# Outer and last attention as pairs inside the head pairs' stream, batch pair by batch pair, with the norms, graph convolution and projections as side tasks

## The chip, the cores and the metric

One Trainium2 chip, one of its cores. Times are device microseconds of one launch. Five engines run at once, each through its own list of instructions, and wait for each other on semaphores: TensorE (PE: matmuls and transposes), VectorE (DVE), ScalarE (ACT: exponentials and copies), GpSimd (POOL: small helpers) and SyncE (SP: it issues the DMAs). Matmuls write into eight PSUM banks of 128x512 fp32 values.

## What is computed

Four graph layers over `x` of 16 batches x 512 nodes x 64 features, each followed by `x = layernorm(x + layer(x))`:

```
L0: v = x with node 0 replaced; 3 times: v = relu([v, adj @ v] @ W1.T + b1) @ W2.T + b2
L1: 8 heads: h = x @ Wh; s = (h @ h.T) * adj; s = -1e16 where s == 0; softmax(s) @ h + bh
    leaky_relu over the 8*128 features, then the same attention once more with W_out (64 wide)
L2: A_hat = D^-1/2 (adj + I) D^-1/2;  (A_hat @ x) @ W_l2.T
L3: h = x @ W; e = leaky_relu(e_src[:, None] + e_dst[None, :], 0.2) * adj; softmax(e) @ h + bias
```

Everything is fp32, and the result is all 16x512x64 values of the last `x`. Nothing in L1 to L3 or in the norms mixes batches.

## The kernel before

`x` lives in SBUF as `X`, four tiles of 128 nodes. The program runs through phases, and one phase has to be over for all 16 batches before the next begins:

1. Loads, transposed adjacency `AT`, layer L0, its norm.
2. The head stream (`heads_pe`, `heads_act`, `heads_dve`, `heads_pool`). A unit of work is a pair: two heads of one batch, 64 pairs (`PAIRS`), and behind them 8 outer pairs (`OPAIRS`: the outer attention of two batches). A pair has 4 steps `t` (128 rows of scores for both heads), and the loop variable `g` counts steps. Each engine's list is written by hand as a software pipeline: in step `g` PE makes the scores of step `g` (L910, L912, L914: high and low halves), and transposes the exponentials of step `g - 2` (L729); the products with the values (L984) follow about 7 steps behind, those with the head weights (L923, L998) 2 and 3 pairs behind. DVE multiplies scores by the adjacency and takes row maxima (L1261), then prepares the exponent (L1312); POOL turns a maximum into a bias (L445 to L450); ACT takes the exponential (L678) and copies transposed tiles out of PSUM (L644).
3. Once per batch (four pairs) the stream also folds the features of the outer attention: twice on PE (L958 for the values, L990 for the scores), with copies through `gT2` and `gTs`.
4. After the stream: norm, graph convolution of L2 (`split_product`, L763 to L765; L1016; L1336), norm, transposes of X (`high_half_x`, `low_half_x`), the last attention (`AttentionPhase`, 16 units of one batch, with its own scores computed as `leaky_relu(es + ed)` by ACT L572 and DVE L1192), norm, and 16 output DMAs. The norms work on chunks of four batches; `take_root` uses the function Sqrt on ACT.

PE waits for its predecessor's maxima before it overwrites a score bank (`h_mx`), for the copies before it overwrites a transpose bank (`h_pt`), and for exponentials two steps old (`h_E`).

Of the kernel before, what the change touches and what calls it, by code (L numbers as in the profile page):

```python
# [5 lines left out]
ALU = mybir.AluOpType  # L6
# [6 lines left out]
P = 128  # L13
B = 16
N = 512
D = 64
# [6 lines left out]
LAG = 3  # L23
LOWEST = -3.0e38
PAIRS = B * HEADS // 2
HSTEPS = PAIRS * T
OPAIRS = B // 2
ALL = PAIRS + OPAIRS
STEPS_ALL = ALL * T
TAIL = 10  # L30
SHRINK = 2.0 ** -40
GROW = 2.0 ** 40

# [6 lines left out]

def exists(index, total):

    return 0 <= index < total if isinstance(index, int) else True


def gnn_stack_program(nc, x, adj, iv, W1, b1, W2, b2, Wh, bh, Wo, bo, W_l2, W_l3, a_l3, bias_l3, out):
    with ExitStack() as ctx:
# [12 lines left out]

        A = sb("A", [P, T, N])
        AT_hi = sb("AT_hi", [P, T, N], F32R)
        AT_lo = sb("AT_lo", [P, T, N], F32R)
        ident = sb("ident", [P, P])
        zeros = sb("zeros", [P, 1])
# [11 lines left out]
        W3_sb = sb("W3_sb", [P, 2, D])  # L77
        W3_hi = sb("W3_hi", [P, 2, D], F32R)
        W3_lo = sb("W3_lo", [P, 2, D], F32R)
        a_src = sb("a_src", [D, 2])  # L80
        a_dst = sb("a_dst", [D, 1])
        a_dst_bc = sb("a_dst_bc", [D, P])
# [17 lines left out]
        newt2 = sb("newt2", [P, GR])  # L100
# [4 lines left out]
        x_st = [x_st_all[:, s, :, :].rearrange("p t (c d) -> p t c d", c=2) for s in range(4)]  # L105
# [8 lines left out]
        pT = pT_all[:, 0, :, :, :]  # L114

        AT = pT[:, 0, :, :]
# [3 lines left out]
        t1, lr = ex[:, 0:2, :], ex[:, 2:4, :]  # L120
        es = sb("es", [P, 2, T, 2])
# [4 lines left out]
        share = sb("share", [P, T, D])  # L126
# [6 lines left out]
        ls = sb("ls", [P, 2, T])  # L133
        rc = sb("rc", [P, 2, T])
        y = sb("y", [P, T, D])
# [13 lines left out]
        with ExitStack() as heads_only:  # L149
            xd = heads_only.enter_context(nc.sbuf_tensor("xd", [P, 2, T, 2, D], F32))  # L150
            rrow = heads_only.enter_context(nc.sbuf_tensor("rrow", [2 * T, 2, P], F32))
            gTs = heads_only.enter_context(nc.sbuf_tensor("gTs", [P, OPAIRS, N], F32))
            gT2 = heads_only.enter_context(nc.sbuf_tensor("gT2", [P, N], F32))
        XT = sb("XT", [P, B * N], F32R)

# [9 lines left out]
        s_ones = sem("s_ones")  # L165
# [8 lines left out]
        s_adb = sem("s_adb")  # L174
# [5 lines left out]
        s_l2_stage = [sem(f"s_l2_stage{s}") for s in range(SLOTS)]  # L180
        s_l2_pe = [sem(f"s_l2_pe{s}") for s in range(SLOTS)]
        s_l2_ev = [sem(f"s_l2_ev{s}") for s in range(SLOTS)]
# [7 lines left out]
        s_xt_st = [sem(f"s_xt_st{j}") for j in range(2)]  # L190
        s_xt_pe = [sem(f"s_xt_pe{j}") for j in range(2)]
        s_xt = [sem(f"s_xt{j}") for j in range(2)]
# [39 lines left out]
        h_gn_pe = sem("h_gn_pe")  # L232
        h_gn = sem("h_gn")
# [9 lines left out]
        s_w3 = sem("s_w3")  # L243
# [6 lines left out]
        s_l2_x = [sem(f"s_l2_x{s}") for s in range(SLOTS)]  # L250
        s_l2_hi = [sem(f"s_l2_hi{s}") for s in range(SLOTS)]
        s_xt_hi = [sem(f"s_xt_hi{j}") for j in range(2)]
        s_at2 = sem("s_at2")

        N_W0, N_WTS = 4 + 4, 9
# [3 lines left out]

        class AttentionPhase:  # L260


            def __init__(self, kind, units, k):
                self.kind, self.units, self.tiles, self.k = kind, units, units * T, k

                self.h_pe = sem(f"{kind}_h_pe")
                self.hf = sem(f"{kind}_hf")
                self.hb = sem(f"{kind}_hb")

                self.mx = sem(f"{kind}_mx")  # L270
                self.neg = sem(f"{kind}_neg")
                self.E = sem(f"{kind}_E")
                self.T = sem(f"{kind}_T")
                self.PT = sem(f"{kind}_PT")

                self.rec = sem(f"{kind}_rec")
                self.AV = sem(f"{kind}_AV")
                self.z = sem(f"{kind}_z")
                self.hn_pe = sem(f"{kind}_hn_pe")
                self.y = sem(f"{kind}_y")  # L280
                self.es_pe = sem(f"{kind}_es_pe")
                self.es = sem(f"{kind}_es")
                self.t1 = sem(f"{kind}_t1")
                self.lr = sem(f"{kind}_lr")

        last = AttentionPhase("last", B, D)

        def iterations(engine, units, body):

            pairs = units // 2  # L290
            for i in (-1, 0, 1):
                body(i, i % 2)
            with engine.Fori(1, pairs // 2 - 1) as r:
                for p in (0, 1):
                    body(2 * r + p, p)
            for i in range(pairs - 2, pairs + 2):
                body(i, i % 2)
# [7 lines left out]
        def batch_of(i, unit_in_pair):  # L305

            carry, u = divmod(unit_in_pair, 2)
            return 2 * (i + carry) + u
# [5 lines left out]
        def _(sp):  # L314
# [25 lines left out]
            for j in range(PAIRS):  # L340
# [4 lines left out]
                if j >= 1:  # L345
                    sp.wait_ge(h_pxn, j)
# [1031 lines left out]
```

## Time and profile before

| | us |
|---|---|
| median of 3 runs (1551.55, 1560.73, 1551.67) | 1551.67 |
| the profiled execution | 1549.62 |
| its span, first to last instruction | 1547.8 |

| engine | busy us | share of the span | instructions |
|---|---|---|---|
| PE | 1402.6 | 91% | 7996 |
| DVE | 1201.7 | 78% | 2770 |
| ACT | 1074.6 | 69% | 2481 |
| POOL | 434.3 | 28% | 1002 |

The profile's forty slices show PE at nine tenths or more in slices 9 to 29 and less behind them. Its granted clock is 9 tenths of full speed or more through the head stream, and between 6 and 8 tenths in the last eight slices. Busy shares are averages over phases with different limits, so the rows below are taken phase by phase. Times that are called spacing are differences between the starts of neighbouring rows: matmul records overlap each other, so their durations can't simply be added.

### The profile page before, as it was taken

The numbers are of one execution on the slowest core, as the hardware profiler recorded it, in microseconds if no ns is written. First come the engines' busy times: TensorE is split into PE (matmuls) and PEld (weight loads), VectorE is DVE, ScalarE is ACT, GpSimd is POOL, SyncE is SP. The second block draws the span as 40 slices with busy tenths as digits, with TensorE's granted clock in tenths as the row PEclk, the third lists the DMA queues.
The fourth block names the chain that finished last, engine by engine and source line by source line (L and its number), as shares of the span: only waits on it lengthen the run. The fifth ranks groups of instructions, "written<-read, shape, count | busy, mean of one in ns | idle before, by whom it ended". The sixth has DMA issues, their size and how long they took to land. (4 is left out here: it accounts for less than half of the span.)

```text
span 1547.8 us, 26838 instructions
## 1 busy us (share of the span) xinstructions
PE 1402.6 (91%) x7996; PEld 826.2 (53%) x7996; DVE 1201.7 (78%) x2770; ACT 1074.6 (69%) x2481; POOL 434.3 (28%) x1002
## 2 busy tenths in 40 slices
PE   6998589999999999999999999999999857699992
PEld 5665345554554555545555545545554426488881
DVE  3325588898888888888888888888888879566767
ACT  3213278888787888887887878878878753587772
POOL 1010043333333333333333333333333313310100
PEclk9999889999999999999999999999999988687786
DMA  8100000000000000000000000000000000000002
GB/s 147 17 1 0 0 10 20 22 19 19 22 15 22 15 22 22 15 22 15 22 22 15 22 21 16 22 15 22 22 15 2 1 1 1 0 1 1 0 1 54
DMA packets 41992, 27.09 MB, mean 18 GB/s; under 512 B 31616, under 2 KB 33152, under 8 KB 41856
## 3 DMA queue, kind: packets, MB, share of 16 engines
q1 hardware_dynamic: 39872, 24.79, 6.1%
q8 instruction: 64, 1.05, 0.3%
q10 hardware_dynamic: 1984, 0.66, 0.2%
q14 instruction: 72, 0.59, 0.1%
HBM read 23.08 MB, written 2.36 MB: 16 GB/s over the span
## 5 line engine op out<-in xcount | busy, mean ns | idle before, releaser
L678 ACT ACTIVATE pr<-ex,ng 128x512 f32<-128x512 f32 x576 | 411.9, 719 | 165.8 <-POOL ng L450 122.3
L1261 DVE CUSTOM_DVE_ANT_0 sc<-bank,A 128x512 f32<-128x512 f32 x576 | 374.2, 687 | 143.4 <-PE bank L914 141.3
L1312 DVE SCALAR_TENSOR_TENSOR ex<-sc 128x512 f32<-128x512 f32 x576 | 372.6, 688 | 0.0
L729 PE MATMUL bank<-ident,pr 128*128 128x128 f32 x2560 | 361.7, 283 | 4.4 <-ACT pT_all L644 2.4
L729 PEld LDWEIGHTS bank<-ident,pr 128*128 128x128 f32 x2560 | 286.2, 144 | 129.5 <-issue 106.7
L644 ACT COPY pT_all<-bank 128x512 f32<-128x512 f32 x576 | 304.6, 581 | 35.8 <-PE bank L729 35.7
L445 POOL TENSOR_SCALAR pb<-mx 128x2 f32<-128x2 f32 x288 | 133.6, 464 | 662.6 <-DVE mx L1261 659.2
L984 PE MATMUL bank<-pT_all,xd 128*64 128x512 f32 x1024 | 262.1, 611 | 0.0
L910 PEld LDWEIGHTS bank<-x_st_all,hr 64*128 64x128 f32 x512 | 48.1, 184 | 210.8 <-issue 164.8
L446 POOL TENSOR_SCALAR pn<-mx 128x2 f32<-128x2 f32 x288 | 146.7, 509 | 0.0
L910 PE MATMUL bank<-x_st_all,hr 64*128 64x512 f32 x512 | 128.8, 499 | 6.6 <-DVE mx L1261 5.1
L678 ACT ACTIVATION_READ_ACCUMULATOR pr<-ex,ng 128x1 f32 x576 | 110.4, 192 | 0.0
L914 PE MATMUL bank<-x_st_all,hr 64*128 64x512 f32 x512 | 102.3, 395 | 0.0
L912 PE MATMUL bank<-x_st_all,hl 64*128 64x512 f32 x512 | 102.2, 395 | 0.0
L984 PEld LDWEIGHTS bank<-pT_all,xd 128*64 128x64 f32 x1024 | 56.4, 135 | 79.4 <-issue 78.4
L450 POOL TENSOR_TENSOR ng<-pb,pn 128x2 f32<-128x2 f32 x288 | 89.2, 310 | 24.0
L998 PE MATMUL bank<-hf,wo_all 128*64 128x512 f32 x256 | 69.0, 616 | 19.7 <-ACT gTs L694 19.7
L1273 DVE SCALAR_TENSOR_TENSOR hf<-hf 128x512 f32<-128x512 f32 x128 | 82.4, 685 | 0.0
L659 ACT ACTIVATE hf<-bank,bh_col 128x512 f32<-128x512 f32 x128 | 81.7, 696 | 0.0
L853 PE MATMUL bank<-hb,pT_all 128*128 128x64 f32 x512 | 77.7, 306 | 0.4 <-ACT pT_all L582 0.4
L763 PE MATMUL bank<-AT_hi,v_hi_all 128*128 128x512 f32 x128 | 53.8, 420 | 25.9 <-POOL v_lo_all L460 18.9
L853 PEld LDWEIGHTS bank<-hb,pT_all 128*128 128x128 f32 x512 | 76.7, 230 | 0.6 <-ACT pT_all L582 0.6
(167 smaller groups left out, 1855.2 us busy)
## 6 DMA issues: line engine op xcount, KB each, us to landing
hb<-rc_rows SPq DMA_DIRECT2D x128, 128.0 KB, 2.8
G<-in_x_dram SPq DMA_DIRECT2D x4, 512.0 KB, 8.8
X<-in_x_dram SPq DMA_DIRECT2D x4, 512.0 KB, 6.7
out_dram<-X SPq DMA_DIRECT2D x16, 128.0 KB, 2.2
A<-in_adj_dram SPq DMA_DIRECT2D x4, 256.0 KB, 4.8
rc_rows<-rrow SPq DMA_DIRECT2D x64, 4.0 KB
v_st_all<-in_L_gnn_Wh_dram ACTq DMA_DIRECT2D x4, 128.0 KB, 5.9
wo_all<-in_L_gnn_W_out_dram SPq DMA_DIRECT2D x1, 256.0 KB, 2.8
```

The costliest lines, as they stand in the source:

```text
L445: pool.tensor_scalar(pb[:, f, :], mx2[:, f, :], 0.0, GROW, ALU.is_equal, ALU.mult).then_inc(h_pb, 1)
L446: pool.tensor_scalar(pn[:, f, :], mx2[:, f, :], -GROW, None, ALU.mult).then_inc(h_pb, 1)
L644: act.copy(pT_all[:, iq % 2, h, :, tq * P:(tq + 1) * P], banks[2 + h][:, :].rearrange("p (m c) -> p m c", m=T)).then_inc(h_pt, 1)
L678: act.activation(pr[:, 2 * f + h, :], ex[:, 2 * f + h, :], ACT.Exp, bias=ng2[:, f, h:h + 1], scale=-GROW, accum_out=h_ls[:, i % 2, h, t:t ...
L729: return pe.transpose(to, of, ident[0:parts, 0:parts])
L853: mm = pe.matmul(banks[6 + slot][:, part * D:(part + 1) * D], pT[:, slot, m, part * P:(part + 1) * P], hb[:, slot, m, 0:D], start=(m == 0) ...
L910: pe.matmul(banks[h][:, :], left_hi[side[h]], xh[bp][side[h], :], start=True, stop=False)
L912: pe.matmul(banks[h][:, :], left_lo[side[h]], xh[bp][side[h], :], start=False, stop=False)
L914: pe.matmul(banks[h][:, :], left_hi[side[h]], xl[bp][side[h], :], start=False, stop=True)\
L984: mm = pe.matmul(banks[4][h * D:(h + 1) * D, :], val, pT_all[:, ia % 2, h, m, :], start=(m == 0), stop=(m == T - 1))
L1261: dve.tensor_tensor_reduce(sc[:, 2 * f + h, :], banks[h][:, :], A[:, t, :], 1.0, LOWEST, ALU.mult, ALU.max, mx2[:, f, h:h + 1]).then_inc(h ...
L1312: dve.scalar_tensor_tensor(out=ex[:, 2 * f + h, :], in0=sc[:, 2 * f + h, :], scalar=0.0, in1=sc[:, 2 * f + h, :], op0=ALU.is_equal, op1=AL ...
```

## The change

There is one stream. The list `ORDER` names what is in each pair slot: `H` a pair of heads, `O` the outer attention of batch pair q, `L` the last attention of batch pair q, `None` nothing. With 8 head pairs a period, O follows four head pairs, one period after the heads it needs, and L ends the period, two periods after. At the end, where the heads have run out, come three empty slots, O of batch pair 7, two empty, L of 6, nine empty, L of 7, and seven more to drain: 94 + 7 slots for 80 real pairs.

Everything that stood between the attentions is now a side task of a slot, for one batch pair at a time, set in tables: `V_TR` (transposes that give the outer attention's values, in place of L958), `PROP` and `PROP_W` (graph convolution), `X_TR`, `EDGE`, `VALUE` (transposed X and the projections of L3), three norms (`LN_...`), and the output DMAs. The norms use new functions: the reciprocal root is `exp(-0.5 * ln(v))` on ACT, and its Newton step is made by POOL. L3's scores become a max of two linear forms: PE makes one as an outer product (`left`, `right`), DVE adds `ed_bc` and `es_col` and takes the max; `ed_bc` is a row written to DRAM and read back to all 128 partitions. The last attention uses the pairs' engines and lines, two batches at a time instead of one. A second, masked copy of the adjacency, `A3`, is made at the start.

```diff
+ORDER = []
+for period in range(OPAIRS):
+    ORDER += [("H", 8 * period + r) for r in range(4)]
+    if period >= 1:
+        ORDER += [("O", period - 1)]
+    ORDER += [("H", 8 * period + r) for r in range(4, 8)]
+    if period >= 2:
+        ORDER += [("L", period - 2)]
+ORDER += [None] * 3 + [("O", 7)] + [None] * 2 + [("L", 6)] + [None] * 9 + [("L", 7)]
...
+def layernorm_steps(layer, q, pair):
+
+    for table, offset in ((LN_SUM, 3), (LN_SQUARE, 4), (LN_VAR, 5), (LN_ROOT, 6), (LN_NEWTON, 7), (LN_NORM, 9)):
+        table.setdefault(T * pair + offset, []).append((layer, q))
...
+    layernorm_steps(0, q, outer + 3)
+    PROP_SPLIT[T * (outer + 3) + 10] = q
+    pair = slot(outer + 6)
+    PROP[T * pair] = q
...
+            def ln_root(k, q):
+
+                r = st_rstd[:, k, :]
+                act.wait_ge(n_ssq[k], q + 1)
+                if q >= 1:
+                    act.wait_ge(n_norm[k], q)
+                act.activation(r, st_ssq[:, k, :], ACT.Ln, bias=eps_c[:, 0:1], scale=1.0 / D).then_inc(n_ln[k], 1)
+                act.wait_ge(n_ln[k], q + 1)
+                act.activation(r, r, ACT.Exp, scale=-0.5).then_inc(n_root[k], 1)
...
+                    if kind(j) == "L":
+                        q = index(j)
+                        if t == 0:
+                            dve.wait_ge(l_bc, 32 * (q + 1))
+                            dve.wait_ge(l_es, q + 1)
```

The order of ACT's list in the head stream before, one pair from its first copy (`bank` to `pT_all`), in rows that repeat from pair to pair (`ex`, `ng`, `pr`: exponent, bias, result; `hf`: head features):

```order
L644 COPY pT_all<-bank 128x4x128 x2
L678 ACTIVATE pr,h_ls<-ex,ng 128x512 x2
L621 CAST hr<-bank 128x512
L635 COPY rrow<-bank 8x128
L644 COPY pT_all<-bank 128x4x128 x2
L678 ACTIVATE pr,h_ls<-ex,ng 128x512 x2
L644 COPY pT_all<-bank 128x4x128 x2
```

The same place of the change, in the slot in which the first norm of batch pair 0 takes its root (`st_rstd`):

```order
L685 COPY pT_all<-bank 128x4x128 x2
L719 ACTIVATE pr,h_ls<-ex,ng 128x512 x2
L645 ACT_TABLE_LOAD
L645 ACTIVATE st_rstd<-st_ssq,eps_c 128x8
L647 ACT_TABLE_LOAD
L647 ACTIVATE st_rstd<-st_rstd 128x8
L685 COPY pT_all<-bank 128x4x128 x2
L700 ACTIVATE hf<-bank,bh_col 128x512 x2
L719 ACTIVATE pr,h_ls<-ex,ng 128x512 x2
```

Two table loads and two small functions stand between the exponential of step t = 2 and the copy of step t = 3. The list has this group 24 times, 48 loads.

PE's list before, the first step of a head pair (`x_st_all`, `hr`, `hl`: the sides of the scores):

```order
L910 MATMUL bank<-x_st_all,hr 128x512 x2
L912 MATMUL bank<-x_st_all,hl 128x512 x2
L914 MATMUL bank<-x_st_all,hr 128x512 x2
L729 MATMUL bank<-ident,pr 128x128 x8
L984 MATMUL bank<-pT_all,xd 64x512 x4
```

The same of the change, in a slot with `PROP_W` (`eT`: the convolution's first product):

```order
L898 MATMUL bank<-x_st_all,hr 128x512 x2
L900 MATMUL bank<-x_st_all,hl 128x512 x2
L902 MATMUL bank<-x_st_all,hr 128x512 x2
L779 MATMUL bank<-ident,pr 128x128 x8
L980 MATMUL bank<-w_bd,eT 128x128 x4
L1027 MATMUL bank<-pT_all,xd 64x512 x4
```

The side task stands between the transposes and the products with the values. And the end of PE's list in the change, from the last product of the graph convolution of batch pair 7:

```order
L980 MATMUL bank<-w_bd,eT 128x128 x4
L779 MATMUL bank<-ident,X 128x128 x4
L996 MATMUL bank<-G,u_st 128x512
L918 MATMUL bank<-u_st,G 128x2 x4
L889 MATMUL bank<-AT 128x512 x2
L1004 MATMUL bank<-w_bd,G 128x128 x4
L889 MATMUL bank<-AT 128x512 x4
L779 MATMUL bank<-ident,pr 128x128 x8
L889 MATMUL bank<-AT 128x512 x2
L779 MATMUL bank<-ident,pr 128x128 x24
L1027 MATMUL bank<-pT_all,G 64x512 x8
L779 MATMUL bank<-ident,z 128x128 x4
```

From the second row on, every row belongs to batch pair 7: no row of another batch pair stands between its links.

## Rows read from the trace of the kernel before

**Rows 1.** Windows: us, busy (x count) per engine, PE clock, DMA share, GB/s
```profile
192.30:1138.30 946.00, 919.51 (x5455) 478.33 (x5455) 810.45 (x1877) 762.69 (x1827) 333.37 (x786) 0.99 0.06 19
1138.30:1265.10 126.80, 112.56 (x685) 59.50 (x683) 105.42 (x241) 94.68 (x224) 39.22 (x97) 1.00 0.01 3
...
1343.80:1521.00 177.20, 166.54 (x1024) 142.00 (x1024) 116.79 (x323) 126.64 (x274) 17.67 (x64) 0.80 0.00 1
1521.00:1547.80 26.80, 0.00 (x0) 0.00 (x0) 21.36 (x42) 6.37 (x9) 0.00 (x0) 0.50 0.36 78
```

**Rows 2.** Windows again: one head pair, from reciprocal to reciprocal on DVE
```profile
1084.28:1098.26 13.98, 13.98 (x85) 7.08 (x84) 12.43 (x30) 11.56 (x29) 5.08 (x12) 1.00 0.07 21
```

**Rows 3.** Timeline of PE, two steps: start, us, operation, [idle before <-releaser]
```profile
1090.35 1.07 PE L923 MATMUL bank<-z,v_st_all 64*128 64x512 f32 x4
...
1092.37 1.08 PE L984 MATMUL bank<-pT_all,xd 128*64 128x512 f32 x4
1093.38 0.50 PE L910 MATMUL bank<-x_st_all,hr 64*128 64x512 f32 x2
...
1094.27 1.09 PE L729 MATMUL bank<-ident,pr 128*128 128x128 f32 x8
1095.29 1.94 PE L984 MATMUL bank<-pT_all,xd 128*64 128x512 f32 x8
1097.16 0.50 PE L910 MATMUL bank<-x_st_all,hr 64*128 64x512 f32 x2
```

**Rows 4.** Timeline of PE: what a batch adds to the head stream
```profile
707.62 1.08 PE L958 MATMUL bank<-fold,gT 128*128 128x64 f32 x8
...
710.39 1.02 PE L990 MATMUL bank<-gT,fold 128*64 128x512 f32 x2
...
718.13 1.08 PE L998 MATMUL bank<-hf,wo_all 128*64 128x512 f32 x4 [1.34 <-ACT gTs L694]
```

**Rows 5.** Timeline of PE: operations that become side tasks
```profile
1238.63 0.60 PE L729 MATMUL bank<-ident,z 128*128 128x128 f32 x4
...
1293.27 0.39 PE L763 MATMUL bank<-AT_hi,v_hi_all 128*128 128x512 f32 x1
1293.50 0.39 PE L764 MATMUL bank<-AT_lo,v_hi_all 128*128 128x512 f32 x1
...
1295.34 3.73 PE L1016 MATMUL bank<-w_bd,sc 128*128 128x128 f32 x32
```

**Rows 6.** Timeline of ACT: steps of the head stream, and a table load
```profile
1092.29 1.05 ACT L644 COPY pT_all<-bank 128x512 f32<-128x512 f32 x2
1093.23 1.27 ACT L659 ACTIVATE hf<-bank,bh_col 128x512 f32<-128x512 f32 x2
1094.38 0.73 ACT L678 ACTIVATE pr<-ex,ng 128x512 f32<-128x512 f32 x1
...
1271.51 1.28 ACT L505 ACT_TABLE_LOAD   x1
1272.80 0.21 ACT L505 ACTIVATE root<-vare 128x16 f32<-128x16 f32 x1
```

**Rows 7.** Timeline of POOL: one small operation in the head stream
```profile
1095.88 0.60 POOL L445 TENSOR_SCALAR pb<-mx 128x2 f32<-128x2 f32 x1 [1.71 <-DVE mx L1261]
```

**Rows 8.** Timeline of DVE: norm and graph convolution
```profile
1265.11 1.22 DVE L1078 TENSOR_REDUCE mean<-X 128x16 f32<-128x1024 f32 x1
...
1300.39 4.21 DVE L1336 SCALAR_TENSOR_TENSOR X<-bank,dinv,X 128x128 f32<-128x128 f32 x16
```

**Rows 9.** Timelines of PE and DVE: the last outer pair, alone
```profile
1247.26 0.50 PE L910 MATMUL bank<-x_st_all 64*128 64x512 f32 x2 [1.32 <-DVE mx L1261]
...
1264.38 0.69 DVE L1306 TENSOR_TENSOR X<-X,hf 128x512 f32<-128x512 f32 x1
```

**Rows 10.** DMA issues: KB each, median us from issue to landing
```profile
hb<-rc_rows SPq DMA_DIRECT2D x128, 128.0 KB, 2.8
out_dram<-X SPq DMA_DIRECT2D x16, 128.0 KB, 2.2
```

More of the change, by code:

```diff
@@ L14 @@
 B = 16
+P = 128
+B = 16
 N = 512
@@ new lines, with slot @@
+TAKEN = set()
+def slot(first):
+    while first in TAKEN:
+        first += 1
+    TAKEN.add(first)
+    return first
+for q in range(OPAIRS):
+    assert slot(AT_PAIR["O", q] + 3) == AT_PAIR["O", q] + 3
+    assert slot(AT_PAIR["L", q] + 3) == AT_PAIR["L", q] + 3
+SIDES, STAGE = {}, {}
+for b in range(1, B):
+    first = AT_PAIR["H", 4 * b]
+    pair = first - 2 if first - 2 not in TAKEN else first - 1
+    assert slot(pair) == pair
+    SIDES[T * pair] = b
+    if b >= 2:
+        STAGE[T * (AT_PAIR["H", 4 * (b - 2) + 3] + 2) + 2] = b
+        assert pair >= AT_PAIR["H", 4 * (b - 2) + 3] + 3
@@ L463, in _ @@
[L463 to L468 removed]
+                if g in STAGE:
+                    stage_batch(STAGE[g])
+                for k, q in LN_NEWTON.get(g, ()):
+                    newton(k, q)
@@ L718, in _ @@
-            for c in range(CHUNKS - 2, CHUNKS):
-                high_half_x(1, c)
-            for b in range(B - 4, B):
-                evacuate_x(1, b)
-            attention(last)
-            layernorm(3)
+            side_high(0)
+            features_high(0)
+            act.wait_ge(s_w3t_pe, 1)
+            act.copy(w3T, banks[4][0:D, 0:P]).then_inc(s_w3t, 1)
+            for t in range(T):
+                act.wait_ge(s_at2, t + 1)
+                act.activation(AT_hi[:, t, :], AT[:, t, :], ACT.Copy, scale=dinv[:, t:t + 1]).then_inc(s_at2_hi, 1)
@@ L1019, in _ @@
-            for s in range(SLOTS):
-                pe.wait_ge(s_l2_ev[s], 2 * (B // 2 // SLOTS))
-            transposed_x(1)
-            attention(last)
+                if t == 3 and kind(j - 2) == "H":
+                    i = index(j - 2)
+                    pe.wait_ge(h_pxn, i + 1)
+                    pe.wait_ge(*reader6)
+                    pe.wait_ge(*reader7)
+                    for h in range(2):
+                        rows = slice(h * D, (h + 1) * D)
+                        pe.matmul(banks[6 + h][:, :], wm_raw[rows, i % 4, h * HID:(h + 1) * HID], pxn[rows, :],
+                                  start=True, stop=True).then_inc(h_Z, 1)
+                    reader6, reader7 = (h_z, 2 * i + 1), (h_z, 2 * i + 2)
@@ L1348, in _ @@
-            dve.wait_ge(s_a1, T)
-            attention(last)
-            dve.wait_ge(last.z, last.units)
-            layernorm(3)
+                if t == 2 and kind(j - 2) == "H":
+                    i = index(j - 2)
+                    dve.wait_ge(h_av, RANK[j - 2] + 1)
+                    dve.wait_ge(h_rcbc, 32 * (i + 1))
+                    if i >= 1:
+                        dve.wait_ge(h_Z, 2 * i)
+                    if any(kind(c) in ("O", "L") for c in range(j - 2)):
+                        dve.wait_ge(o_tr, sum(kind(c) in ("O", "L") for c in range(j - 2)))
+                    dve.tensor_tensor(pxn[:, :], banks[4][:, :], rcbc, ALU.mult).then_inc(h_pxn, 1)
```

1320 lines of the change are left out of this document (640 added, 680 removed).

## The prediction

> **What bounds the kernel now.** I read the table by windows first, then the timelines. The 64 head pairs last from 192.3 to 1138.3 us, 946 us, and PE is busy in 919.5 of them at a clock of 0.99 [rows 1]. In one pair of 13.98 us PE is busy all the time, DVE for 12.43, ACT for 11.56, POOL for 5.08 [rows 2]. So the head stream goes at PE's speed and only less PE work or fewer PE waits make it shorter. Once per batch it has extra: a fold for the values of 1.08 us, a fold for the scores of 1.02, and a wait of 1.34 us for `gTs` [rows 4].
>
> Behind it the reader should see something else. From 1138.3 to the end at 1547.8 are 409.5 us. The eight outer pairs take 126.8, the last attention 177.2 for eight batch pairs, 22.2 each, at a clock of 0.80, and the norm and output at the end 26.8 with no PE instruction at all [rows 1]. What is left of the 409.5, some 79 us, is norms, convolution and transposes. Here engines wait for each other, and this is what the change moves under the head stream.
>
> **The change part by part.** I cost what goes into the stream by PE's time, since PE has no slack there, and then look for what DVE, ACT and POOL add as stalls. The sum is made against the span of 1547.8.
>
> Head pairs: 946 less the fold for the values (15 inside the 946, 1.08 each, 16) and less the wait for `gTs`. That wait comes because the product of the next head pair follows the copy at once. With an O or L between head pairs 4b+3 and 4b+4 the product comes one slot later; this holds for 13 of the 15 batches, 1.34 each, 17. Left: 913.
>
> An O slot costs PE four times the scores (spacing 0.89) and transposes (1.02), the products with values (1.01 + 1.87 + 1.01 over the steps) and the transposes of z (0.60): 12.1 [rows 3, 5]. Seven O are in the stream ahead of the drain: 85. An L slot differs in the scores, four fp32 instructions on 64 rows, which the head weights' product prices at 1.0 (1.07 busy) [rows 3]: 4 x 2.02 + 3.9 + 0.6 = 12.6, six of them: 76. On its own the last attention costs 22.2 a batch pair.
>
> Side tasks on PE for one batch pair: 12 products of the convolution at 0.23 spacing, 2.8; the second product, a quarter of 3.73, 0.93; two groups of four transposes, 1.2; `VALUE` like the second product, 0.93; `EDGE` like the scores' fold, 1.0; its eight tiny products, at most like `VALUE`, 0.9 [rows 4, 5]. Sum 7.8, six times: 47.
>
> Stalls by norms. DVE gets per norm four operations on 512 columns at 0.61 (half of 1.22), and per batch pair the convolution's 4.21/4 = 1.05 and two of 0.6 [rows 8]: at most some 2 us in one slot, and DVE has 1.55 us to spare in each [rows 2]. Local overload is a few tenths; I count 0.2 a norm.
>
> ACT's part is worse. The rows of order show two table loads at each root. A load takes 1.28 and the next function starts 1.29 after it; the small function takes 0.21 [rows 6]. The block is 2 x (1.28 + 0.21) = 3.0. It stands in front of the copy that in the trace begins at 1092.29 [rows 6]. PE overwrites that copy's bank at 1094.27 [rows 3]; the first head's half is done half of 1.05 after its start, 1092.8, so 1.4 are spare. Stall: 3.0 - 1.4 = 1.6 us. The leaky relu, the bias and the exponential behind it are late too, but exponentials have some 2 us before PE transposes them. POOL's Newton step, four operations at 0.2 to 0.6 [rows 7], delays one bias by some 1.5 and stays inside that. So 1.8 a norm, 18 norms ahead of the drain: 32. Bounds: 0, where ACT's spare time swallows it, and 5.5, where the block of 3.0 and a Newton step of 2.5 both land on PE.
>
> The Trainium skill (ScalarE: Activation LUTs, section "Table sets: the hidden batching unit") says that ln and then exp need one load, since one set has both. By that the block would be 1.7 and the stall 0.3, some 27 us less over 18 norms with what it hides in the tail. The order of this program has two loads per root, and the order decides.
>
> Start of the drain: 192.3 + 913 + 85 + 76 + 47 + 32 = 1345.
>
> The drain, link by link, all of it exposed. (a) The last head pair's products queue behind L of batch pair 5; its rest and the folds and copies to the first scores of O7: 17. (b) O7's four steps at 3.5, and alone a pair needs 1264.38 - 1247.26 + 0.69 = 17.8 from its last scores to X [rows 9]; but L6 starts when its `ed_bc` has landed, and its four steps stand in DVE's list ahead of the norm: from O7's first scores to that sum some 43. (c) The norm: 4 x 0.61, a square of 0.6, the block of 3.0, Newton 1.5, handovers: 9.5. (d) Split, convolution, second product, update: 9. (e) The second norm: 9.5. (f) X transposed, `EDGE`, the two forms 1.3, a row to DRAM and back, for which I take 1.3 and 2.8 (128 KB, here it is 256) [rows 10]: 9.5. (g) L7: three steps of 3.2, then 17.8: 27.5. (h) Norm 9.5 and output 2.2. Sum 137. I add 10 since PE is mostly idle here and such stretches of before show a clock of 0.5 to 0.8 [rows 1], at which products take up to twice as long.
>
> Span: 1345 + 147 = 1492. The profiled execution lies 1.8 above its span and the median of the runs 2.05 above that: 1496. I say **1495**, 3.6% less than 1551.67.
>
> What hides what: norms, convolution and projections of DVE and ACT cost nothing in the stream only as long as PE is full. SP's queue: `EDGE`'s four DMAs go ahead of a head pair's reciprocal rows, which have some 8 us until `pxn` needs them; no cost.
>
> **The rivals.**
> *The roots are swallowed.* ACT has 2.4 us to spare in a slot [rows 2], two thirds of the block. For it: a slot later all is recovered. Against: the copy has 1.4. It would give 1495 - 32 = 1463.
>
> *DVE becomes the bound.* 12.43 plus the side tasks: per batch pair 7.3 + 1.05 + 1.8 [rows 8]. If the waits for PE that make up its spare time can't be used, because its maxima wait for scores and PE waits for its maxima, all of that lands on the path: 10.2 x 6 = 61, giving 1556, no change. For it: the outer pairs of before, where PE was busy only 112.56 of 126.8 [rows 1], waited for DVE's maxima (1.32) [rows 9]. Half of it would give 1525.
>
> *The late exponential echoes; slower.* The block delays the features' activation on ACT, DVE waits for that in its list ahead of the next exponents, and ACT waits for those: the 3.0 would be paid twice and Newton's 2.5 once, 8.5 a norm in 18 norms: 1495 + 18 x 6.7 = 1616. It decides above (1567 - 1495)/18 + 1.8 = 5.8 us a norm. Against: each of these has 1 to 3 us of slack in the steady pair, and PE's own stall gives ACT time back.
>
> *A load costs more than its record.* ACT would have to finish the exponential in front (0.73) before it loads: twice 0.7 more a norm, 18 x 1.4 = 25, giving 1520. Against: the row of before has the next function right behind the load [rows 6]. The Trainium skill (ScalarE: Activation LUTs, "What ACT_TABLE_LOAD costs") gives 1.28 us for the load and about 1.38 for a drain; by that each block were 2.8 us longer, and 24 of them give 1562. The trace shows the 1.28 and no drain.
>
> *The drain is longer than its links.* Every link is a handover in an in-order queue, and at half clock throughout it would take 25 more: 1520.
>
> **How the numbers follow.** Chances: main case with its own range 1475 to 1520, 0.47; roots swallowed 0.13; load dearer 0.08; drain longer 0.10; DVE bound, half or all, 0.14; echo, slower, 0.08. The range leaves out most of the echo and the full DVE case above, and below only what beats the swallowed roots: 1455 to 1545. A measurement of this kernel tells about 1% from no change, 1536 to 1567. Faster by more: 0.47 + 0.13 + 0.08 + 0.10 and a fourth of the DVE case, 0.81. Within 1%: 0.10. Slower: 0.09.
>
> **What would show it.** Right: slots of `H` at 14 us spacing without side tasks, PE above 95% busy to about 1345; a PE wait for `pT_all` of 1 to 2 us once a root; L slots near 13 us; the drain 140 to 155 us with PE mostly idle. Wrong: PE waits for `mx` in most slots (DVE bound), waits for `pr` of 3 us and more (echo), a gap between load and function (dear load), or a stream that ends at 1345 and a drain far from 147.

## The result, and the profile after

| | us |
|---|---|
| before, median of 4 runs | 1554.88 |
| changed kernel, median of 4 runs (1537.56 to 1542.01) | 1538.8 |
| ratio, 95% interval | 0.990 (0.986 to 0.994) |
| its profiled execution, and its span | 1542.01, 1540.2 |

The forecast was 1495. The sign was right and the range held the time, but the gain is 1.0% and not 3.6%, and the time is 44 us above the forecast. The profiled execution shows at once where they are. Windows of the changed kernel: stretch, length, then busy time (count) of PE, PEld, DVE, ACT, POOL, PE's granted clock, DMA share, GB/s.

```profile
194.20:1398.00 1203.80, 1129.57 (x6561) 586.45 (x6562) 1026.22 (x2349) 983.13 (x2287) 389.42 (x980) 0.99 0.06 19
1398.00:1540.20 142.20, 86.72 (x362) 46.04 (x361) 62.16 (x127) 68.03 (x132) 12.90 (x50) 0.75 0.05 14
1078.90:1238.80 159.90, 148.79 (x870) 77.11 (x868) 135.55 (x309) 130.56 (x303) 50.23 (x129) 1.00 0.07 20
```

The first row is the stream, the second the drain, the third one full period of ten slots (eight head pairs, O5, L4). The drain takes 142.2 us where 147 were forecast. The stream takes 1203.8 where the forecast has 1345 - 192.3 = 1152.7: all of the miss, and a little more, is there (51.1, less 4.8 that the drain gives back). A period takes 159.9; its forecast was 8 x 913/64 + 12.1 + 12.6 + 7.8 + 3 x 1.8 = 152.

What PE waits for in the stream stands in the view of waits (releaser: us in total, times, longest):

```profile
PE bank L779 <- ACT pT_all L685: 33.9, 20, 2.4
PE bank L898 <- DVE mx L1268: 21.9, 29, 1.5
PE bank L911 <- DVE hl L1193: 9.7, 18, 1.1
PE bank L1044 <- ACT gTs L731: 3.2, 3, 1.2
PE bank L779 <- DVE X L1335: 2.6, 6, 0.4
```

`pT_all` is the wait that was forecast for the table loads, 18 times 1.6 us, 28.8; its sum is nearly that. `mx`, `hl` and X are waits for DVE, 34.2 us together. The head stream of before [rows 1] has 6.6 us of waits for DVE in the same view:

```profile
PE bank L998 <- ACT gTs L694: 19.7, 15, 1.7
PE bank L910 <- DVE mx L1261: 5.1, 7, 1.5
PE bank L910 <- DVE hl L1247: 1.5, 1, 1.5
```

One root, in the slot of an L one period earlier, as ACT and PE show it (timelines: start, us, engine, line, operation, [idle before <-releaser]):

```profile
1058.93 0.19 ACT L719 ACTIVATION_READ_ACCUMULATOR pr<-ex,ng 128x1 f32 x1
1059.14 1.28 ACT L645 ACT_TABLE_LOAD   x1
1060.43 0.30 ACT L645 ACTIVATE st_rstd<-st_ssq,eps_c 128x8 f32<-128x8 f32 x1
1060.75 1.28 ACT L647 ACT_TABLE_LOAD   x1
1062.05 0.21 ACT L647 ACTIVATE st_rstd<-st_rstd 128x8 f32<-128x8 f32 x1
1062.16 1.06 ACT L685 COPY pT_all<-bank 128x512 f32<-128x512 f32 x2
...
1062.87 1.12 PE L779 MATMUL bank<-ident,pr 128*128 128x128 f32 x8 [1.60 <-ACT pT_all L685]
```

That is the forecast, link by link: the block of 3.0, then the copy, then PE, 1.6 late. In the period of the third row (1078.9 to 1238.8) the three roots cost 1.60, 1.75 and 2.35.

One wait of the other kind is in slot 64, three behind an O (slots are counted from 0 in `ORDER`; timeline of DVE, then of PE):

```profile
1198.48 0.68 DVE L1324 TENSOR_TENSOR yn<-bank,h_rc 128x512 f32<-128x512 f32 x1
1199.20 0.69 DVE L1329 TENSOR_TENSOR X<-X,yn 128x512 f32<-128x512 f32 x1
1199.81 0.68 DVE L1268 CUSTOM_DVE_ANT_0 sc<-bank,A 128x512 f32<-128x512 f32 x1
...
1201.63 0.68 DVE L1193 TENSOR_TENSOR hl<-bank,hr 128x512 fp32r<-128x512 f32 x1
```

```profile
1201.17 0.50 PE L898 MATMUL bank<-x_st_all,hr 64*128 64x512 f32 x2 [0.67 <-DVE mx L1268]
...
1202.46 1.13 PE L911 MATMUL bank<-z,v_st_all 64*128 64x512 f32 x4 [0.33 <-DVE hl L1193]
```

The two operations that add O's result to X stand ahead of the maxima, and these come late. That is one part of the wait; e12 shows another. In slot 59, three behind an L, the same place also holds a norm's sum of squares, and the wait is 1.26. In the slots that follow these two, 60 and 65, PE waits for `mx` once more, 0.74 and 0.50.

### The profile page after: what moved, and what is told of

Its sections match the earlier page's. It is cut to its first block, busy times and chain, and to the rows that moved or that the text cites. A ratio compares the mean times of both kernels' runs of the same rounds, so it can differ in the third digit from the quotient of the medians.

```text
span 1540.2 us, 25584 instructions
## 1 busy us (share of the span) xinstructions
PE 1376.3 (89%) x7535; PEld 740.2 (48%) x7535; DVE 1168.0 (76%) x2611; ACT 1101.9 (72%) x2503; POOL 422.5 (27%) x1066
## 4 chain that ended last, share of the span: by engine, by line
PE 35%; issue 26%; POOL 10%; DVE 7%; ACT 7%; POOLq 0%; DVEq 0%; ACTq 0%
PE bank L1027 10%; PE bank L779 10%; POOL pb L537 4%; POOL pn L538 3%; PE bank L898 3%; POOL ng L542 2%; ACT pr L719 2%; DVE ex L1310 2%; ACT L645 2%; PE bank L1044 2%; DVE sc L1268 2%; PE bank L911 2%; PE bank L902 2%; PE bank L900 2%; ACT pT_all L685 1%
## 5 line engine op out<-in xcount | busy, mean ns | idle before, releaser
L779 PE MATMUL bank<-ident,pr 128*128 128x128 f32 x2560 | 354.2, 282 | 43.7 <-ACT pT_all L685 43.7
L779 PEld LDWEIGHTS bank<-ident,pr 128*128 128x128 f32 x2560 | 282.0, 143 | 174.4 <-issue 143.3
L685 ACT COPY pT_all<-bank 128x512 f32<-128x512 f32 x640 | 339.4, 582 | 35.3 <-PE bank L779 34.8
L898 PE MATMUL bank<-x_st_all,hr 64*128 64x512 f32 x512 | 128.6, 499 | 22.1 <-DVE mx L1268 21.9
L538 POOL TENSOR_SCALAR pn<-mx 128x2 f32<-128x2 f32 x288 | 138.9, 482 | 0.0
L542 POOL TENSOR_TENSOR ng<-pb,pn 128x2 f32<-128x2 f32 x288 | 92.6, 321 | 24.0
L911 PE MATMUL bank<-z,v_st_all 64*128 64x512 f32 x256 | 70.4, 622 | 10.3 <-DVE hl L1193 9.7
L1256 DVE SCALAR_TENSOR_TENSOR ex<-ed_bc,es_col,bank 128x512 f32<-128x512 f32 x64 | 44.9, 742 | 33.6 <-PE bank L889 17.7
L1027 PE MATMUL bank<-pT_all,G 128*64 128x512 f32 x256 | 66.8, 631 | 2.2 <-ACT pT_all L685 2.2
```

Of the source, the lines that this page charges most:

```text
L538: pool.tensor_scalar(pn[:, f, :], mx2[:, f, :], -GROW, None, ALU.mult).then_inc(h_pb, 1)
L542: pool.tensor_tensor(ng2[:, f, :], pb[:, f, :], pn[:, f, :], ALU.add).then_inc(h_ng, 1)
L685: act.copy(pT_all[:, n % 2, h, :, tq * P:(tq + 1) * P], banks[2 + h][:, :].rearrange("p (m c) -> p m c", m=T)).then_inc(h_pt, 1)
L779: return pe.transpose(to, of, ident[0:parts, 0:parts])
L898: pe.matmul(banks[h][:, :], left_hi[side[h]], right_hi[side[h], :], start=True, stop=False)
L1027: mm = pe.matmul(banks[4][h * D:(h + 1) * D, :], val, pT_all[:, n % 2, h, m, :], start=(m == 0), stop=(m == T - 1))
```

## The experiments

The times are medians; each ratio is against the kernel before, run on the same chip. The changed kernel, e1 to e4, e5 to e8, e9 to e11 and e12 ran on different occasions, and the kernel before had medians of 1552.8 to 1558.5 beside them, so a difference of a few us between groups is better read from the stream of the profiled executions, where neighbouring slots can be compared one by one. "The stream" below is the time from the first scores to the first scores of L5, 1187.6 us in the changed kernel: all of it but L5's own slot. Stream and falls of the clock (last section) are those of one profiled execution of each.

| run | median us | ratio (95%) | stream | PE clock falls to 0.50 |
|---|---|---|---|---|
| changed kernel | 1538.8 | 0.990 (0.986 to 0.994) | 1187.6 | 3 times |
| e1 no table loads | 1490.99 | 0.957 (0.954 to 0.959) | 1149.9 | 0 |
| e2 norms thin on DVE | 1521.91 | 0.976 (0.973 to 0.979) | 1177.0 | 5 |
| e3 both | 1471.5 | 0.944 (0.942 to 0.947) | 1136.1 | 0 |
| e4 root a step later | 1522.8 | 0.978 (0.975 to 0.980) | 1168.6 | 0 |
| e5 3 of 12 products | 1523.21 | 0.980 (0.977 to 0.984) | 1176.0 | 5 |
| e6 addition moved | 1538.08 | 0.990 (0.986 to 0.993) | 1188.0 | 4 |
| e7 root on GpSimd | 1499.51 | 0.965 (0.962 to 0.969) | 1151.2 | 1 |
| e8 e6 and e7 | 1499.84 | 0.965 (0.962 to 0.968) | 1152.1 | 0 |
| e9 update thin | 1533.78 | 0.985 (0.983 to 0.988) | 1186.0 | 6 |
| e10 e7, DVE's norms spread | 1489.43 | 0.956 (0.954 to 0.959) | 1141.6 | 0 |
| e11 two roots in one block | 1536.11 | 0.986 (0.983 to 0.989) | 1186.6 | 6 |
| e12 e3 and e9 | 1465.24 | 0.942 (0.937 to 0.947) | 1131.3 | 0 |

**e1_noload.** What do the loads cost?

```diff
-act.activation(r, st_ssq[:, k, :], ACT.Ln, bias=eps_c[:, 0:1], scale=1.0 / D).then_inc(n_ln[k], 1)
+act.activation(r, st_ssq[:, k, :], ACT.Identity, bias=eps_c[:, 0:1], scale=0.0).then_inc(n_ln[k], 1)
 act.wait_ge(n_ln[k], q + 1)
-act.activation(r, r, ACT.Exp, scale=-0.5).then_inc(n_root[k], 1)
+act.activation(r, r, ACT.Copy, scale=1000.0).then_inc(n_root[k], 1)
```

> The changed kernel with the logarithm and the exponential of every norm's root put in as two ScalarE functions of the same size that need no table (a scale of 0 with a bias, then a factor): instruction for instruction the same, without the two table loads of 1.28 us per root. The norm's values are no longer those of the reference; the time of everything else stays. Theory A (ScalarE's root holds TensorE up, through the copy pT_all that comes late: 1.60, 1.75 and 2.35 us in one ten-slot period, 5.7 of about 160 us, and 43.7 us in 25 waits over the whole run): those waits go, the run gains 35 to 44 us, and comes to about 1,500 us. Theory B (the late copies only hide a shortage of VectorE that shows itself once they are gone): TensorE's waits move from pT_all to mx and hl, and the gain is 5 to 15 us. In both TensorE waits no more than a few us for pT_all in all.

47.8 us less, more than theory A asked for, and far from theory B. In the stream 1187.6 becomes 1149.9, 37.7 less: the waits for `pT_all` that stay there are 1.0 us, and the waits for DVE did not grow into the gap (`mx` 23.5 in the stream against 21.9). Between the two profiled executions, 49.5 us apart, the other 12.1 come behind it, in L5's slot and the drain. So the loads' price was paid by the critical path, and no shortage of DVE took their place.

**e2_thin.** What do the norms' four DVE operations cost?

```diff
-chained(dve.tensor_reduce(total.rearrange("p (t b) -> p t b", t=T), x_groups(q), AX.X, ALU.add))
+chained(dve.tensor_reduce(total.rearrange("p (t b) -> p t b", t=T)[:, 0, :], x_groups(q)[:, 0, :, :], AX.X, ALU.add))
...
```
(cut: centring and normalising likewise; the sum of squares reads `[:, :, :, 0:8]`)

> The changed kernel with the norms' work on VectorE cut to a fraction: sum, centring and normalising touch only the first of the node tiles, the sum of squares reads 8 of 64 features. Tables, roots and every other instruction stay; the norm's values are no longer those of the reference. Theory A (table loads only): the waits for pT_all stay at about 40 us, the ones for mx (25.2 us in 32) and hl (9.7 us in 18) shrink by no more than half, gain under 12 us. Theory B (VectorE's lumps late in a step cost as much as ScalarE's): waits for mx and hl in the stream nearly go and the X_TR wait in the drain (11.4 us for the norm of the last pair) falls below 8: gain 20 to 35 us.

16.9 us less, between the two. `pT_all` stays at 41.2 in 25, and `mx` falls from 25.2 in 32 to 15.9 in 21. The last wait of the norm in the drain falls from 11.4 to 9.8, less than theory B asked for.

**e3_both.** Both edits.

> Both edits in one kernel: no table loads and the norms' VectorE work cut to a fraction; the norm's values are no longer those of the reference. If the stream of the changed kernel is TensorE's own work plus stalls of these two causes, a ten-slot period falls from about 160 us to TensorE's busy time in it, 149 us, and the run gains 11 x 7.5 periods = 80 us less what does not sum: 1,455 to 1,485 us. Theory A and B add (the gain is that of the two single edits together). If instead the period stays above 153 us, something that neither theory names (the order of the side tasks on TensorE itself, the granted clock) holds the rest.

67.3 us less, against 47.8 + 16.9 = 64.7 for the two alone: they add, with a little to spare. A period is 151.2, with PE busy for 147.7. The period's forecast without roots was 146.6, so PE's work was priced 1.1 low. The waits that stay are all for DVE (view of waits, that period of e3):

```profile
PE bank L911 <- DVE hl L1193: 1.5, 3, 0.9
PE bank L898 <- DVE mx L1268: 1.5, 2, 0.8
PE bank L779 <- DVE X L1335: 0.5, 1, 0.5
```

**e4_root7.** Does it matter in which step the root stands?

```diff
-    for table, offset in ((LN_SUM, 3), (LN_SQUARE, 4), (LN_VAR, 5), (LN_ROOT, 6), (LN_NEWTON, 7), (LN_NORM, 9)):
+    for table, offset in ((LN_SUM, 3), (LN_SQUARE, 4), (LN_VAR, 5), (LN_ROOT, 7), (LN_NEWTON, 8), (LN_NORM, 9)):
```

> The changed kernel with each root one step later (offset 7 for 6, its last refinement 8 for 7), the sum of squares' slot unchanged; exact. In the step of offset 6 ScalarE now has only its exponentials and copies; in step 7 nothing waits for the root at once. Theory A (a root costs TensorE what ScalarE's block is longer than its spare time, wherever it stands): each root still stalls TensorE by 1.3 to 1.9 us, and the gain is 0 to 8 us. Rival (the stall is partly the root's own wait for VectorE's sum of squares in the same step, which holds ScalarE's queue and with it the copy): the stall falls to about 1.2 us from a mean of 1.9, and the gain is 10 to 20 us.

16 us less, the size that the rival gave, but not by its reason: ACT is idle ahead of the load in neither kernel. Timelines of ACT and PE of e4, in the slot of an L:

```profile
1205.17 1.28 ACT L645 ACT_TABLE_LOAD   x1
...
1208.19 1.06 ACT L685 COPY pT_all<-bank 128x512 f32<-128x512 f32 x2
...
1208.90 1.12 PE L779 MATMUL bank<-ident,pr 128*128 128x128 f32 x8 [0.26 <-ACT pT_all L685]
```

The block is the same, 3.02 from the load to the copy. In the changed kernel PE asks for the bank 2.1 us after the load begins (1062.87 - 1.60 - 1059.14), here 3.5 us after (1208.90 - 0.26 - 1205.17). Offset 6 stands ahead of a step in which ACT also has the bias `hf` and PE wants the transposes early; behind offset 7 PE has its double product of 1.9 us first [rows 3]. The roots in this period cost 0.26, 1.06 and 1.63 where they cost 1.60, 1.75 and 2.35, and the waits for `pT_all` in the stream fall to 18.5. A table of one number per norm is worth 1%.

**e5_prop3.** Is a slot without a wait bound by PE?

```diff
-split_product(banks[6], 0).then_inc(p_pe, 1)
+pe.matmul(banks[6][:, :], v_hi[0][:, 0, :], AT_hi[:, 0, :], start=True, stop=False)
+pe.matmul(banks[6][:, :], v_hi[0][:, 0, :], AT_lo[:, 0, :], start=False, stop=False)
+pe.matmul(banks[6][:, :], v_lo[0][:, 0, :], AT_hi[:, 0, :], start=False, stop=True).then_inc(p_pe, 1)
```

> The changed kernel with 3 of the graph convolution's 12 products per batch pair; the convolution's sum over node tiles is left out. In the slot that holds these products TensorE shows no wait (16.9 us busy of 16.9). Theory A (where no root and no late update falls, the stream is TensorE's work, one for one): the slot falls from 16.9 to 14.8 us and the eight batch pairs give back 8 x 2.1 = 16 us or a little more (the clock of the drain). Theory B (VectorE is the bound there too, and TensorE only looks busy): the slot falls by less than 1 us and the run by less than 7 us.

Theory A: 15.6 us less, and the slot falls from 16.9 to 14.7. So PE's side tasks were rightly counted one for one.

**e6_xsplit.** Can the update's second half go to a step with more room?

```diff
...
+                if t == (3 if j < XU else 1) and kind(j - 3) in ("O", "L"):
+                    q, r = index(j - 3), OL_RANK[j - 3]
                     dve.wait_ge(o_nrm, r + 1)
                     dve.tensor_tensor(x_two(q), x_two(q), two(yn[:, :]), ALU.add).then_inc(o_x, 1)
```
(`XU` is the slot in which the drain begins)

> The changed kernel with one VectorE instruction moved: the addition of an outer or last attention's result to X (0.6 us) goes from the second step of the slot three behind to its fourth step, in the stream only; exact. In the changed kernel TensorE waits 0.67 to 1.26 us for mx and 0.33 for hl right behind that place, in two of ten slots. Theory (the short third step, 2.97 us on TensorE against 3.65 us of VectorE, has no room for the update, while the fourth has 1.4 us): these waits fall by about 0.6 us each, 13 slots, gain 6 to 10 us. Rival (VectorE is short over the whole slot, so the wait comes back a step later): the wait moves to another step and the gain is under 3 us.

The rival: 0.7 us less, nothing that can be measured. The slots show why. The wait in slot 64 falls from 0.67 to 0.32 and the slot from 15.7 to 15.3; slot 65 rises from 14.5 to 15.2. Slot 59 falls by 0.7 and slot 60, with its root, stays at 16.7; a fourth fall of the clock takes part of that gain back. In e6, from 1200.2 to 1218.5 (addition, sum, centring, `side_low`, sum of squares among the steps' own operations), DVE's timeline shows two idle times, of 0.29 and 0.30: over such a stretch DVE has hardly any spare time, and an operation moved inside it mostly moves the wait.

**e7_bits.** A root without the loads that still computes the norm: GpSimd's first guess from the bits, then three refinements.

```diff
-                for k, q in LN_ROOT.get(g, ()):
-                    ln_root(k, q)
...
+    for table, offset in ((LN_SUM, 3), (LN_SQUARE, 4), (LN_VAR, 5), (LN_ROOT, 6), (LN_NEWTON, 7), (LN_NEWTON2, 8), (LN_NORM, 9)):
...
+                chained(pool.tensor_scalar(r.bitcast(I32), v.bitcast(I32), -0.5, 1597463007.0, ALU.mult, ALU.add))
+                chained(refine(k))
```
(cut: at `LN_ROOT` GpSimd makes the guess and refines it, at `LN_NEWTON` and `LN_NEWTON2` it refines once each)

> The changed kernel with the root of each norm taken without ScalarE: GpSimd makes a first guess from the variance's bit pattern (an int32 view times -0.5 plus a constant) and refines it three times instead of once, one refinement a step; exact to fp32. No table is loaded in the stream, as with the loads replaced (1,491 us against 1,539), but GpSimd gets 9 more small operations of 0.2 to 0.6 us per norm. Theory A (the loads are the cost, GpSimd's work hides): 1,490 to 1,497 us. Rival (GpSimd's block stands ahead of the next biases, so ScalarE's exponentials come late as in the echo of the forecast): TensorE waits for pT_all or pr again after each root by 1 us or more, 1,510 us or more.

39.3 us less, theory A with 2.5 us more than its upper end. The stream is 1151.2, as in e1 (1149.9), so GpSimd's extra work hides there; the rest of the span is 153.0 against 146.3 in e1, since in the drain the refinements stand behind one another with no cover (the wait for X there is 12.1, in e1 7.7).

**e8_bits_xs.** e6 and e7 together.

> The last two edits together, exact. If the root's stalls and the late update's stalls are independent, the gains add: about 1,482 to 1,488 us. If the waits for mx that VectorE's update causes were partly made by ScalarE's late features, the sum falls short by 3 us or more.

The same as e7: the moved addition brings nothing without the roots either. The period is 154.3 against 153.8: slot 59 falls by 0.7 and slot 60 rises by 0.7, slot 64 falls by 0.4 and slot 65 rises by 0.7.

**e9_noupd.** The update cut to a quarter, at its place.

```diff
...
-dve.tensor_tensor(x_two(q), x_two(q), two(yn[:, :]), ALU.add).then_inc(o_x, 1)
+dve.tensor_tensor(x_two(q)[:, 0, :], x_two(q)[:, 0, :], yn[:, 0:2 * D], ALU.add).then_inc(o_x, 1)
```
(cut: the operation on `yn` likewise)

> The changed kernel with the update of X by an outer or last attention (two VectorE operations of 0.6 us each, three slots behind it) done on the first of four node tiles only; the rest of the update is left out. Some 0.9 us of VectorE's time are taken away 16 times, at the very place that the move of e6 showed to be short. Theory (from the update to the end of the next slot VectorE runs without a pause, so there its time is the stream's time, and moving work inside gives nothing while removing it gives it all): slots 59 and 64 fall by 0.7 to 0.9 us each, the run gains 11 to 15 us. Rival (the wait for mx is the shadow of something else, such as a late bias of GpSimd): under 4 us.

5.0 us less: neither by the medians; the stream falls by only 1.6. Slot 59 falls by 0.8 and slot 64 by 0.4, but slot 60, which the edit doesn't touch, is 18.2 instead of 16.7. In e9 all five slots of this kind take 18.1 to 18.3, in the changed kernel two of five. That turned out to be PE's clock (last section).

**e10_bits_sp.** e7, and the norms' DVE steps placed by what else DVE has in a slot.

```diff
 offsets = 3, 4, 5, 6, 7, 8, 9
+    if layer == 1 and q <= 5:
+        offsets = 3, 4, 7, 8, 9, 10, 11
+    if layer == 2 and q <= 4:
+        offsets = 13, 14, 15, 16, 17, 18, 19
...
```
(cut: the output DMAs of these batch pairs move with the norm)

> The kernel of e7 with the norms' VectorE steps given to slots in which VectorE has nothing beside its steps: the last layer's norm ten steps later, the middle layer's sum of squares and normalising two steps later, for the batch pairs of the stream; exact. Theory (VectorE is the bound only where side work meets within a slot; placed where 1.5 us a slot are spare it costs nothing): the waits of 1.12 us in slot 60 and some 0.5 of the 1.26 in slot 59 go, a ten-slot period falls from 153.8 to 151.5 to 152.5 us, and the run to 1,485 to 1,492 us. Rival (VectorE is short on the whole, work moved returns as a wait elsewhere, as the addition did in e6): period above 153.3, 1,497 to 1,502 us.

The theory: 10.1 us less than e7, nearly all of it in the stream (1151.2 to 1141.6), with DVE's work the same (windows of e10 and, above, of the changed kernel: one period):

```profile
1061.00:1213.30 152.30, 148.05 (x868) 77.17 (x866) 135.45 (x310) 121.84 (x290) 59.11 (x156) 1.00 0.06 20
```

DVE is busy for 135.45 of 152.3 where it was 135.55 of 159.9. So it is not short on the whole, and e6 moved work within a full stretch, this one out of it. The kernel computes what the reference asks for and is 4.4% faster than before, 3.2% faster than the changed kernel: the best version of this study.

**e11_merge.** Two roots share a block, both logarithms first.

```diff
+    if layer == 1 and 1 <= q <= 5:
+        tables = ((LN_SUM, 3), (LN_SQUARE, 4), (LN_VAR, 5), (LN_ROOT, 10), (LN_NEWTON, 11), (LN_NORM, 13))
...
                 for k, q in LN_ROOT.get(g, ()):
-                    ln_root(k, q)
+                    ln_log(k, q)
+                for k, q in LN_ROOT.get(g, ()):
+                    ln_power(k, q)
```

> The changed kernel with the middle layer's norm of five batch pairs shifted by four steps, so that its root stands in the step of the last layer's root: first both logarithms, then both exponentials, two table loads for two roots; exact. Ten loads of 1.28 us go. Theory (a block of 3.0 us costs what it exceeds ScalarE's spare time, and two more functions of 0.3 us add only themselves): the wait of 1.75 us in slot 60 goes, that in slot 61 grows by 0.3 to 0.6, gain 5 x 1.3 = 5 to 8 us. Rival (two norms' VectorE and GpSimd work in the same steps costs as much): within 2 us of the changed kernel.

2.7 us less, 1.0 in the stream. By its waits the theory is right: in the period shown the 1.75 is gone and the 2.35 has become 2.65. But slot 61 takes 19.7 where 17.3 plus 0.3 was due: the clock falls behind the longer wait, here and in three more periods, and two waits for DVE (0.26, 0.33) follow. The saved loads were given back.

**e12_both_noupd.** e9's edit where there are no roots.

> The kernel of e3 (no table loads, the norms' VectorE work cut to a fraction) with the update of X by an outer or last attention cut to its first node tile as in e9; norm and update are not the reference's. In e9 the wait for mx fell, but TensorE's clock sank to 0.50 for 3.3 us six times in the stream where it does so three times in the changed kernel, 1.5 us lost each time; in e3 it never sinks. Theory (e9's gain of 5 us is what the shorter update gives, less the clock's three more losses of 1.5 us): without roots there are no such losses, slots 59 and 64 fall by 0.4 to 0.8 us each, and the run gains 8 to 13 us against e3, to 1,459 to 1,464 us; a ten-slot period is 149.5 to 150.5 us against TensorE's 147.7 busy in it. Rival (the update's cost is made up elsewhere in the slot whatever the clock does): under 5 us, 1,467 us or more.

6.3 us less than e3 by medians that were taken on two occasions, between the two; the stream falls by 4.8, which is the rival's size. With no clock losses on either side the update's excess is worth 0.4 to 0.5 a slot and no more, and waits of 0.43 for `mx` and 0.33 for `hl` stay (with the whole update the first was 0.67). Timelines of DVE and PE of e12 in slot 64 say what they are:

```profile
1153.67 0.29 DVE L1329 TENSOR_TENSOR X<-X,yn 128x128 f32<-128x128 f32 x1
1154.32 0.69 DVE L1268 CUSTOM_DVE_ANT_0 sc<-bank,A 128x512 f32<-128x512 f32 x1 [0.36 <-PE bank L902]
...
1154.21 1.04 PE L779 MATMUL bank<-ident,pr 128*128 128x128 f32 x8
1155.68 0.50 PE L898 MATMUL bank<-x_st_all,hr 64*128 64x512 f32 x2 [0.43 <-DVE mx L1268]
```

DVE has even been waiting for PE here (0.36). In a plain head slot PE has the product with the output weights between these transposes and the next scores, 1.08 us. Three slots behind an O or L there is no such product, and PE is at the next scores before DVE has made two maxima. PE's saved work turns into a wait.

## Why the prediction was wrong

**The sum of the stream.** Forecast: 1152.7 = 1111.2 work of PE + 9.5 idle time kept from before (26.5 less 17) + 32 for norms. Measured: 1203.8 = 1129.6 busy + 74.2 idle. So 18 us of the 51 are work and 33 idle time, and of the 33 the waits for DVE are 24 (34.2 less the 10.2 that were counted) and those for `pT_all` some 4.

**The step that failed** is "Local overload is a few tenths; I count 0.2 a norm". It set DVE's share of the stream to 18 x 0.2 = 3.6 us on top of the 6.6 of before. The waits for DVE are 34.2. The load was there; what failed is the step from DVE's spare time in a slot to PE's waits. The argument was that DVE has 1.55 us to spare in a slot and gets at most 2. The spare time is real (e10), but it isn't spread over the slot, and the forecast looked at a slot where it had to look at a step: PE's steps in the head pair are 3.78, 3.4, 2.97 and 3.84 us long [rows 3 shows the first], DVE's load in them is about 3.8, 2.45, 3.65 and 2.45. DVE's only two idle times in the pair of before are these (timeline of DVE, before):

```profile
1087.67 0.69 DVE L1261 CUSTOM_DVE_ANT_0 sc<-bank,A 128x512 f32<-128x512 f32 x1 [0.88 <-PE bank L914]
...
1094.48 0.69 DVE L1261 CUSTOM_DVE_ANT_0 sc<-bank,A 128x512 f32<-128x512 f32 x1 [0.68 <-PE bank L914]
```

Ahead of the third step, at 1087.67, 0.88 is free, and there the change puts the two operations of the update (1.33 us in slot 64), the sum of squares and `side_low`. The update wasn't in the forecast's stall terms at all, although O and L bring it themselves. e2, e9 and e12 show parts of this cost: in the stream the norms' DVE work is worth 13.8 us where there are no roots (e1 to e3), the update 4.8 (e3 to e12). In e12, with both cut, 21.5 us of waits for DVE stay in the stream (`mx` 10.1, `hl` 8.7, X 2.7), 15 more than in before. Where they come from is read from rows and not shown by an edit of its own: DVE's fixed step where PE has less to do, as the rows of e12 say, and L's slot, which keeps a wait for `hl` of 0.9 to 1.1 in every run.

**The second step that was off is O's and L's price.** 12.1 and 12.6 are what PE does for them, and as work they were nearly right: in e3's period PE is busy 147.7 where 146.6 were forecast, 1.1 more, some 7 us over the stream. As time they were too low, for the reason just given. Of the 18 us of extra work 9 are in e3 as well (1105.4 busy to L5, and with the 14.7 of L5's slot 1120.1, against 1111.2), about 7 of them this. Another 7.6 is what PE is busy for in the stream of the changed kernel and not in that of e1 (1114.9 against 1107.2), some 4 of it in the three falls of the clock. The last 1.8 lie between e1 and e3 and were not taken apart.

**ACT's part was nearly right.** Forecast were 1.6 a root for the block, 28.8 in all. The waits for `pT_all` are 33.9 in the stream and 1.0 of them stay in e1: 32.9 for the 18 roots, 1.83 each, from 1.60 to 2.35 in the period shown. The table load is 1.28 and the function follows at once, as in the trace of before [rows 6]. e1 shows that the loads cost 37.7 in the stream and 47.8 altogether, since the roots of the drain are on the path too (they were in the forecast's links at 3.0 each) and since the clock's falls go with them. The place of the root mattered more than I had seen: the spare time of 1.4 was read at one copy of four, and one step later it is 2.8 in the same slot (e4).

**What a load costs, and how many there are.** The next function starts 1.29 after the load, and the exponential's last record ahead ends (1059.12) as the load starts (1059.14). The Trainium skill (ScalarE: Activation LUTs, section "What ACT_TABLE_LOAD costs") has about 1.38 us of drain with each load; the trace doesn't agree. Each root has two loads, in the rows above. By the Trainium skill (ScalarE: Activation LUTs, section "Table sets: the hidden batching unit") a logarithm and an exponential after it need one; this program has two.

**The `gTs` waits** went as forecast: 3 stay, 3.2 us, where before had 15 of 19.7; I had said 2 stay.

**The drain** was 5 under its forecast of 147, and close in most of its links. (a) 19 against 17; (b) from O7's first scores to the norm's sum 46 against 43; (c) 9.5 against 9.5; (d) 10.6 against 9; (e) 10.2 against 9.5; (f) 7.3 against 9.5; (g) 28.8 against 27.5; (h) 10.7 against 11.7: 142.1. The links' measured times contain the low clock (0.75), for which the forecast added 10 on top of its links' 137; 5 would have done. Two rows of PE's timeline bound link (f):

```profile
1493.37 1.12 PE L779 MATMUL bank<-ident,X 128*128 128x128 f32 x4 [11.40 <-DVE X L1230]
...
1500.63 2.08 PE L889 MATMUL bank<-AT 64*128 64x512 f32 x4
```

**The rivals.** *The roots are swallowed*: refuted by the waits and by e1. *DVE becomes the bound*: this is what happened beside the main case, at about half its price (34.2 us of waits against 61). Half of it gives 1525 by the forecast, and PE's extra work is most of the rest to 1538.8. I had given it 0.14; it and the roots are not alternatives, they add (e3), and the forecast let them exclude each other. *The echo*: no wait for `pr` shows up; e7 puts more work on GpSimd than the echo needs and costs the stream nothing. *A load costs more than its record*: refuted by the rows above. *The drain is longer*: no.

**The signs I had named.** The plain head slots (4, 5, 8 to 10) are at 14.0, PE waits for `pT_all` once a root, the drain is in its bounds. But L's slot is 16.7 without roots and 18.8 with them, not 13, and PE's share of the stream is 93.8%, not above 95. The forecast's sign for "DVE bound" was a wait for `mx` in most slots; it is in four of ten, and costs enough.

## What to carry to other kernels

Where one engine is full, price what is added by steps, not by slots: the time of a step is that of its slowest engine, and a side operation is free only if its own step has room for it, or the next ones before somebody waits. Two shortages on two engines add (e3); where they fall in one slot, one can hide part of the other (slot 60 waits 0.74 for `mx` behind a root, 1.10 in e1 without it). A table load among small functions is better replaced by arithmetic on an idle engine: here 39 of the 48 us came back (e7), and the kernel still computes what the reference asks for; and before anything is rewritten, one number that says in which step a block stands is worth trying.

## What the hardware did that I had not expected

PE's granted clock falls inside the stream. Timeline of PE and windows of the changed kernel around one such place:

```profile
1287.03 0.40 PE L902 MATMUL bank<-x_st_all,hr 64*128 64x512 f32 x2
1289.18 1.83 PE L779 MATMUL bank<-ident,pr 128*128 128x128 f32 x8 [1.76 <-ACT pT_all L685]
1290.80 1.06 PE L779 MATMUL bank<-ident,xd 128*128 128x128 f32 x4
1291.80 2.38 PE L1027 MATMUL bank<-pT_all,xd 128*64 128x512 f32 x8
```

```profile
1286.40:1289.20 2.80, 1.04 (x9) 0.53 (x7) 2.77 (x6) 2.76 (x6) 1.33 (x5) 1.00 0.00 0
1289.20:1292.50 3.30, 3.30 (x14) 2.56 (x16) 2.55 (x6) 3.30 (x9) 1.44 (x5) 0.52 0.00 0
1292.50:1295.00 2.50, 2.50 (x15) 0.79 (x11) 0.26 (x2) 2.50 (x8) 0.00 (x0) 0.95 0.00 0
```

The transposes take 1.83 where they take 1.1, at half clock, 1.2 instead of 2.4 GHz, for some 3.3 us; then the clock is back. The slot is 18.1 instead of 16.7, so one fall costs 1.4 us beside the wait of 1.76 ahead of it. What PE did before: waits of 1.26 and 0.33 some 7 us earlier, then this one. The other two falls in the stream of the changed kernel come behind 1.26, 0.33 and 1.75, and behind 0.73 and 2.34; one read in e9 behind 0.59, 0.33 and 1.75; the one in e7 behind 1.26 and 0.33, with no root near. But in the period shown above 1.26, 0.33 and 1.75 are passed without a fall. So it is not fully set by what the rows show, and what decides it stays open.

It matters for reading experiments. An edit that changes the waits changes the number of falls (0 to 6 in the table), which is up to 9 us of 1540: e9 and e11 have 6 falls and gained less than their waits say, e4 and e1 have none and gained more. The kernel before has none in its head stream.
